# One level of Strassen for the feed-forward products, with weight sums made by POOL in HBM, and the value product of the attention turned round

## The edit

A product of matrices cut in two by two quarters is made from seven quarter products in place of eight, for gate, up and down. Five of the seven need a sum or difference of two weight quarters. POOL makes these during the attention: 192 half units, each a load of 1 MB float32, five two-input operations of 128x512 and a store of 640 KB bf16 to a new tensor in HBM. The feed-forward part then reads units of 128x1024, 1344 of them, into 16 slots: sums from that tensor, the other two quarters straight from the float32 weights with a cast. POOL also makes the five sums of the rows (128x4096 bf16 each). The products of gate and up stay in PSUM, three banks each, and DVE combines them between products; DVE also makes the sums of the gated values. The rows of the down product no longer stay on the chip for a whole block: 1024 columns of eight tiles are read from and stored to HBM at each of the 16 down sets. Feed-forward matmuls go from 12288 to 10752.

In the attention the exponentials become the weights, and 129 columns of values with a column of ones the moving operand: eight matmuls of 129 columns in a step in place of two of 512. The sum comes out as column 129, per row, so the 2048 ones matmuls and the 64 float32 spreads go. DVE scales by an inverse of 128 rows, and a DMA transposes each head's output. The exponentials have 6 slots in place of 18. The value product of the first stage is turned in the same way, so its transposes go.

```diff
+    ws_hbm = nc.dram_tensor("ws_hbm", [NPREP * 5 * 128, 1024], BF16, kind="Internal")
...
+            def prep_load(hu):
+                u, hf = divmod(hu, 2)
+                if hu >= 2:
+                    e.wait_ge(S["s_pp"], hu - 1)
+                e.dma_start(PRf[:, (hu % 2) * 2048:(hu % 2 + 1) * 2048],
+                            wp_h[u * 128:(u + 1) * 128, hf * 2048:(hf + 1) * 2048]
+                            ).then_inc(S["d_pi%d" % (hu % 2)], 16)
+
+            def prep(hu):
+                u, hf = divmod(hu, 2)
+                if hu + 1 < NHALF:
+                    prep_load(hu + 1)
+                e.wait_ge(S["d_pi%d" % (hu % 2)], 16 * (hu // 2 + 1))
+                if hu >= 2:
+                    e.wait_ge(S["d_po%d" % (hu % 2)], 16 * (hu // 2))
+                ops = GU_OPS if u % 24 < 16 else DN_OPS
+                for c in range(5):
+                    a, b, op = ops[c]
+                    ins = e.tensor_tensor(prep_out(hu, c), prep_in(hu, a), prep_in(hu, b), op)
+                ins.then_inc(S["s_pp"], 1)
+                e.wait_ge(S["s_pp"], hu + 1)
+                src = AP(PR, 8192 + (hu % 2) * 2560, [[13312, 128], [512, 5], [1, 512]])
+                dst = AP(ws_hbm, u * 5 * 131072 + hf * 512, [[1024, 128], [131072, 5], [1, 512]])
+                e.dma_start(dst, src).then_inc(S["d_po%d" % (hu % 2)], 16)
+
+            def xcombine(blk, c, hf):
+                a, z = hf * 2048, (hf + 1) * 2048
+                q11, q12 = xq(blk, 0, 0, a, z), xq(blk, 0, 1, a, z)
+                q21, q22 = xq(blk, 1, 0, a, z), xq(blk, 1, 1, a, z)
+                i0, i1, op = ((q11, q22, ALU.add), (q12, q22, ALU.subtract), (q21, q11, ALU.subtract),
+                              (q11, q12, ALU.add), (q21, q22, ALU.add))[c]
+                e.tensor_tensor(xcomb(c, a, z), i0, i1, op).then_inc(S["s_xc"], 1)
+
+            e.dma_start(PX[:, 16384:20480], wkv_h[:, :]).then_inc(S["d_wkv"], 16)
...
+            chunk(4)
+            prep_load(0)
+            for hu in range(0, 6):
+                prep(hu)
+            chunk(5)
+            chunk(6)
+            for hu in range(6, 14):
+                prep(hu)
+            chunk(7)
+            for hu in range(14, 28):
+                prep(hu)
             e.wait_ge(S["s_q"], 64)
             for j in range(4):
                 e.dma_start(WB[:, j * 8192:(j + 1) * 8192],
                             wo_h[j * 128:(j + 1) * 128, :]).then_inc(S["d_wo"], 16)
+            for hu in range(28, NHALF):
+                prep(hu)
+            e.wait_ge(S["d_po0"], 16 * (NHALF // 2))
+            e.wait_ge(S["d_po1"], 16 * (NHALF // 2))
+            e.wait_ge(S["d_y1T0"], 16 * 16)
+            e.wait_ge(S["d_y1T1"], 16 * 16)
+            for c in range(3):
+                for hf in range(2):
+                    xcombine(0, c, hf)
+            e.wait_ge(S["s_ho"], 64)
+            e.wait_ge(S["s_hy"], 64)
...
+                kind, what = unit_kind(n)
+                if kind == "combo":
+                    e.dma_start(unit(n, 0, 1024), ws_hbm[what * 128:(what + 1) * 128, :]
+                                ).then_inc(S["d_w%d" % s], 16)
+                else:
+                    u, quarter = what
+                    dst = AP(PX, s * 1024, [[20480, 128], [512, 2], [1, 512]])
+                    src = AP(wp_h, u * 128 * 4096 + quarter * 512, [[4096, 128], [2048, 2], [1, 512]])
+                    e.dma_start(dst, src).then_inc(S["d_w%d" % s], 16)
+                if n == 7:
+                    for c in (3, 4):
+                        for hf in range(2):
+                            xcombine(0, c, hf)
...
+            for n2 in range(14):
+                for p in range(4):
+                    e.wait_ge(S["s_e1"], 4 * n2 + p + 1)
+                    r_store(n2, p + 4)
+                for p in range(4):
+                    e.wait_ge(S["s_e7"], 4 * n2 + p + 1)
+                    r_store(n2, p)
+                for tt in range(8):
...
+                for tt in (0, 4, 1, 5, 2, 6, 3, 7):
+                    r_load(n2 + 1, tt)
...
-                for i in range(KT):
-                    mm = e.matmul(ho1[:, :], wkv(i, 1), xc(slot, i),
-                                  start=(i == 0), stop=(i == KT - 1))
+                for j in range(4):
+                    for i in range(KT):
+                        mm = e.matmul(oa1[:, j * 128:(j + 1) * 128],
+                                      xc(slot, i)[:, j * 128:(j + 1) * 128], wkv(i, 1),
+                                      start=(i == 0), stop=(i == KT - 1))
                 mm.then_inc(S["s_v"], 1)
...
             def pv(gp):
                 idx, p = divmod(gp, 16)
                 if p == 0 and idx >= 2:
-                    e.wait_ge(S["s_hoe"], idx - 1)
+                    e.wait_ge(S["s_ost"], idx - 1)
                 for sub in range(2):
                     t = 2 * p + sub
-                    mm = e.matmul(ho2[idx % 2][:, :], vn_ap(t), pt_ap(gp, sub),
-                                  start=(t == 0), stop=(t == 31))
+                    for g in range(3):
+                        mm = e.matmul(oa2[idx % 2][:, g * 130: g * 130 + 129],
+                                      ex(gp, sub * 512 + g * 128, sub * 512 + (g + 1) * 128), vn_ap(t),
+                                      start=(t == 0 and g == 0), stop=(t == 31), skip_group_check=True)
                 if p == 15:
                     mm.then_inc(S["s_ho"], 1)
-
-            def head_sums(idx):
-                if idx >= 1:
-                    e.wait_ge(S["s_rcp"], idx)
-                for r in range(8):
-                    for cg in range(4):
-                        t = r * 4 + cg
-                        mm = e.matmul(sm[32 * cg:32 * cg + 32, :], ONB[:, :],
-                                      pt_ap(idx * 16 + t // 2, t % 2),
-                                      start=(r == 0), stop=(r == 7),
-                                      tile_position=(0, 32 * cg))
-                mm.then_inc(S["s_sums"], 1)
-
-            def head_rep(idx):
-                e.wait_ge(S["s_src"], idx + 1)
-                e.matmul(sm[:, :], ONF[:, :], SR[:, :],
-                         start=True, stop=True).then_inc(S["s_rep"], 1)
+                if p == 2 and idx >= 1:
+                    e.wait_ge(S["s_ye"], idx)
+                for pp in ((), (), (0, 1, 2))[p] if p < 3 else (p,):
+                    for sub in range(2):
+                        t = 2 * pp + sub
+                        mm = e.matmul(oy[:, (idx % 2) * 130: (idx % 2) * 130 + 129],
+                                      ex(gp - p + pp, sub * 512 + 384, sub * 512 + 512), vn_ap(t),
+                                      start=(t == 0), stop=(t == 31), skip_group_check=True)
+                if p == 15:
+                    mm.then_inc(S["s_hy"], 1)
+                elif p >= 2:
+                    mm.then_inc(S["s_pv"], 1)
...
+            def gu_set(qq, s):
+                blk = qq // 4
+                st = qq * 16 + s
+                pair = st // 2
+                up = s % 2
+                k0 = 3 * up
+                ba, bb, bc = bank[k0], bank[k0 + 1], bank[k0 + 2]
+                for mi, m in enumerate(GU_ORDER):
+                    n = qq * NU + s * 7 + mi
+                    take(n)
+                    if m == 4:
+                        if pair >= 1:
+                            e.wait_ge(S["s_z2"], st - 1)
+                            e.wait_ge(S["s_g21" if up else "s_s21"], pair)
+                    elif m == 5:
+                        if pair >= 1:
+                            e.wait_ge(S["s_c22"], st - 1)
+                    elif m == 1:
+                        if pair >= 1:
+                            e.wait_ge(S["s_c11"], st - 1)
+                    elif m == 2:
+                        e.wait_ge(S["s_b1"], st + 1)
+                    elif m == 3:
+                        e.wait_ge(S["s_d"], st + 1)
+                    elif m == 7:
+                        e.wait_ge(S["s_z"], st + 1)
+                    else:
+                        e.wait_ge(S["s_g12" if up else "s_s12"], pair + 1)
+                    out = bb if m in (4, 2) else bc if m in (5, 3, 6) else ba
+                    for k in range(8):
+                        mm = e.matmul(out, unit(n, k * 128, (k + 1) * 128), xmov(blk, m, k),
+                                      start=(m in (4, 5, 1) and k == 0), stop=(k == 7),
+                                      skip_group_check=True)
+                    mm.then_inc(S["s_gu"], 1)
...
+            for qq in range(8):
+                for j in range(8):
+                    pair = qq * 8 + j
+                    g0, u0 = gu_done(qq, 2 * j, 0), gu_done(qq, 2 * j + 1, 0)
+                    e.wait_ge(S["s_gu"], g0)
+                    e.activation(DT[0], bank[1], AF.Copy).then_inc(S["s_b1"], 1)
+                    e.wait_ge(S["s_z2"], 2 * pair + 1)
+                    if pair >= 1:
+                        e.wait_ge(S["s_g21"], pair)
```

(186 more changed lines are left out.)

644 lines of the change are left out of this document (354 added, 290 removed).

## The computation

```python
def _L0_attn_ref(Q_input, Wq, Wk, Wv, Wo):
    H, HD = (16, 128)
    SCALE = 1.0 / np.sqrt(HD)
    b, s, _ = Q_input.shape
    Q = (Q_input @ Wq).reshape(b, s, H, HD)
    K = Q_input @ Wk
    V = Q_input @ Wv
    scores = jnp.einsum('bshd,btd->bhst', Q, K) * SCALE
    attn = jax.nn.softmax(scores, axis=-1)
    head_out = jnp.einsum('bhst,btd->bshd', attn, V)
    return head_out.reshape(b, s, H * HD) @ Wo

def _L0_ffn_ref(x, w_gate, w_up, w_down):
    gate = jnp.einsum('bsd,hd->bsh', x, w_gate)
    up = jnp.einsum('bsd,hd->bsh', x, w_up)
    gated = jax.nn.silu(gate) * up
    return jnp.einsum('bsh,dh->bsd', gated, w_down)

x = _layernorm(x + _L0_attn_ref(x, Wq, Wk, Wv, Wo), axis=-1)
x = _layernorm(x + _L0_ffn_ref(x, w_gate, w_up, w_down), axis=-1)
```

## The kernel as it stood

| | |
|---|---|
| time, median of 2 runs | 4319.19 us (4318.8 to 4319.57) |
| profiled execution, its own time and span of its slowest core | 4321.0 us, 4319.5 us (cores 4311.9 to 4319.5) |
| busy: PE, DVE, ACT, POOL | 4248.4, 942.1, 1213.6, 117.1 us |
| chain that ended last | PE 96% |
| exponentials, first to last start | 313.8 to 1561.0 us |
| first feed-forward matmul, end of the last one | 1638.57 us, about 4281 us |
| POOL, all it does | 225 instructions, all DMA issues, 117.1 us |
| DMA over the span | mean 75 GB/s; reload of rows, 1 MB each, eight together: 41.6 us to landing; store of rows, 1 MB: 5.1 us |
| longest waits of PE | 25.5 us for chunks of x, 9.2 us for DVE at the start of the feed-forward part |

### Its profile

How to read it: one execution, slowest core, us unless ns; L and a number is a source line. 1 busy time by engine, 2 the same in 40 slices (tenths; PEclk the granted TensorE clock), 3 DMA queues, 4 the chain that set the end, 5 groups by cost and what they waited for, 6 DMA issues and landing times.

```text
span 4319.5 us, 51618 instructions; the slowest of 8 cores (4311.9 to 4319.5 us)
## 1 busy us (share of the span) xinstructions
PE 4248.4 (98%) x20896; PEld 1884.0 (44%) x20896; DVE 942.1 (22%) x1354; ACT 1213.6 (28%) x1298; POOL 117.1 (3%) x225
## 2 busy tenths in 40 slices
PE   7999999999999999999999999999999999999997
PEld 3443334444444444444444444444444444444443
DVE  1212223333333442111011011023011111111113
ACT  0008888888888730000000000001000000000001
POOL 0000000000000000000000000000000000000000
PEclk9999999999999999999999999999999999999998
DMA  9333000020120147544433444436644344443343
GB/s 162 63 53 65 1 1 25 36 58 25 41 53 25 47 85 191 113 78 78 77 74 75 78 78 78 74 74 159 152 78 76 73 76 78 78 78 74 74 77 107
DMA packets 78535, 323.17 MB, mean 75 GB/s; under 512 B 39776, under 2 KB 39776, under 8 KB 41824
## 3 DMA queue, kind: packets, MB, share of 16 engines
q0 software_dynamic: 31824, 235.94, 30.2%
q1 hardware_dynamic: 46480, 83.93, 6.3%
HBM read 505.45 MB, written 41.94 MB: 127 GB/s over the span
## 4 chain that ended last, share of the span: by engine, by line
PE 96%; DMA 1%; DVE 1%; ACT 1%; SPq 1%; issue 0%; another core or an unknown queue 0%; ACTq 0%; DVEq 0%; POOL 0%; POOLq 0%
PE ho L289 10%; PE stB L333 5%; PE stA L333 5%; PE stA L390 5%; PE wop L395 5%; PE ho L390 5%; PE stB L390 5%; PE ho L395 5%; PE stA L395 5%; PE sm L390 5%; PE stB L395 5%; PE stA L413 5%; PE ho L413 5%; PE stB L413 5%; PE wop L320 4%; PE sm L300 3%
## 5 line engine op out<-in xcount | busy, mean ns | idle before, releaser
L289 PE MATMUL ho<-PX,KV 128*128 128x512 bf16 x2048 | 609.8, 379 | 0.2 <-ACT PX L430 0.2
L430 ACT ACTIVATE PX<-stA 128x1024 bf16<-128x1024 f32 x512 | 523.7, 1023 | 149.5 <-PE stA L333 133.8
L430 ACT ACTIVATE PX<-stB 128x1024 bf16<-128x1024 f32 x512 | 523.7, 1023 | 72.5 <-PE stB L333 54.8
L440 ACT ACTIVATE SR<-stA 128x512 f32<-128x512 f32 x64 | 38.2, 597 | 1054.2 <-PE stA L390 1054.2
L333 PE MATMUL stA<-QHY,KV 128*128 128x512 bf16 x1024 | 305.3, 380 | 3.7 <-ACT PX L430 2.4
L289 PEld LDWEIGHTS ho<-PX,KV 128*128 128x128 bf16 x2048 | 199.8, 98 | 243.7 <-issue 2.4
L333 PE MATMUL stB<-QHY,KV 128*128 128x512 bf16 x1024 | 304.8, 379 | 0.4
L320 PE MATMUL wop<-WB,QHY 128*128 128x512 bf16 x768 | 282.3, 380 | 0.0
L539 DVE RECIPROCAL RC<-sm 128x512 f32<-128x512 f32 x64 | 214.9, 3357 | 213.4 <-PE sm L308 213.4
L390 PE MATMUL stA<-QHY,PX 128*128 128x512 bf16 x1024 | 234.1, 382 | 9.2 <-DVE PX L566 9.2
L390 PE MATMUL stB<-QHY,PX 128*128 128x512 bf16 x1024 | 231.5, 379 | 0.0
(11 more groups left out here) (110 smaller groups left out, 3746.6 us busy)
## 6 DMA issues: line engine op xcount, KB each, us to landing
PX<-wf_h POOLq DMA_DIRECT2D x192, 1024.0 KB, 8.7
PX<-xt_h POOLq DMA_DIRECT2D x16, 1024.0 KB, 22.4
PX<-xn_h SPq DMA_DIRECT2D x16, 1024.0 KB, 6.7
y1f_hbm<-PX SPq DMA_DIRECT2D x16, 1024.0 KB, 5.1
WB<-y1f_hbm SPq DMA_DIRECT2D x16, 1024.0 KB, 41.6
y_h<-WB SPq DMA_DIRECT2D x16, 1024.0 KB, 9.8
WB<-wq_h POOLq DMA_DIRECT2D x8, 1024.0 KB, 49.5
WB<-wo_h POOLq DMA_DIRECT2D x4, 2048.0 KB, 41.0
```

The costliest lines, as they stand in the source:

```text
L289: mm = e.matmul(ho2[idx % 2][:, :], vn_ap(t), pt_ap(gp, sub), start=(t == 0), stop=(t == 31))
L430: e.activation(PX[:, (gp % PSLOT) * 1024:(gp % PSLOT + 1) * 1024], st2[p % 2][:, :], AF.Exp, scale=SCALE).then_inc(S["s_exp"], 1)
L440: e.activation(silub[pi % 2], bank[2 * (pi % 4)], AF.Silu).then_inc(S["s_silu"], 1)
```

## On the chip

The kernel now needs 7.8% more time.

The kernel with the change takes 4673.59 us in the median of 11 executions, the kernel before 4319.77 in the median of 10. In some executions of either kernel the cores of one half of the chip show a lower granted clock and take longer (up to 4950 and 5124 us), and the ratio leaves these out. It is 1.078, 95% interval 1.074 to 1.082: slower by 7.8%. The profiled execution took 4639.67 us, the span of its slowest core is 4637.9 us.

A forecast was written before the change was run, and what follows sets the result against it. TensorE's stream was taken to bound the kernel: 4319 - 331 (matmuls) - 115 (attention) + 140 (attention's gain lost, later start) + 40 (rows' round trips) = 4053 us; predicted 4055 us, range 3890 to 4270.

The forecast's parts named there:

- The sums end in time for a start near 1670 us: POOL's 192 half units, 4.5 to 9 us each, begun near 105 us, end before a feed-forward start near 1670 us.
- Fewer feed-forward matmuls, 331 us: Feed-forward part on TensorE: 1536 fewer matmuls at 0.216 us each save 331 us, if the combining keeps pace.
- DVE keeps pace with the combining: Gate and up products: DVE's 19 operations take 13.1 us of the 24.2 us that a pair's 112 matmuls last.
- The attention saves 115 us: Attention: 1024 steps take some 1130 us where the exponentials now span 1247, about 115 us saved.
- The strongest way to be slower: POOL needs 11 us a half unit, its 640-piece store dear to issue; start near 2270 us, about 4640 us; slower 0.11.

## Afterwards

### Why the prediction was wrong

The prediction was 4055 us, faster; the kernel takes 4674 us, slower by 7.8%. It is slower because POOL's weight sums end at 1917 us: with the row sums behind them the feed-forward part starts at 1967 us instead of 1639, and TensorE stands still for 320 us before it. With 184 of the 192 half units of sums left out the start is 1469 us and the time 4197 us, 2.9% faster than before the change. That is the main cause. The saving in the feed-forward part that should have stood against it was largely eaten by a second one, the round trips of the rows.

Against the span of the profiled execution, 4638 us, the forecast's sum of 4053 us is 585 us short. 304 of them are the start of the feed-forward part (1967 for a forecast 1664), 272 its length (2636 for 2364), 9 the end behind it.

- **The sums end in time for a start near 1670 us: wrong, by 300 us.** This is the step that failed first. Such a start leaves about 8 us for a half unit (an estimate: 192 of them from 105 us on end at 1641 us, and the row sums follow), which is what five operations of twice DVE's 0.69 us and two issues of 0.53 us add up to. A POOL operation took 1.27 us, inside the 0.69 to 1.4 us that were allowed. But the issue of a store in 640 pieces took 0.92 us, and POOL saw its last operation done only 0.57 us later, so that the work alone was 8.2 us. The sum held nothing for waits for loads, and there were 217 us of them. On average a half unit took 9.3 us, above the upper end of 9; the first operation came at 129 us, and the row sums took 50 us. At 9 us its own sum would have come to 1833 us and, with the row sums, to a start near 1880, which gives the upper bound of its range. The Trainium skill, GPSIMD Engine Reference, "Elementwise — side-by-side cycle accounting", leads to an estimate of 1.12 us for such an operation; the trace has 1.27.
- **Fewer feed-forward matmuls, 331 us: right as a price, and largely eaten by one mis-sized term.** The pace of 0.216 us held wherever TensorE had work. But the store and reload of the rows between two down sets was priced at 5 us each, 40 us in all. It measured 35 us each: with the weight sums left out in both kernels and seven of the eight round trips left out in one, the feed-forward part fell from 2688 to 2440 us. With the sums in place it fell from 2585 to 2640 us to 2384 to 2404, about 30 us each. The forecast divided the 41.6 us in which eight loads of 1 MB landed together by eight. But TensorE waits for the whole chain, the last store and then the loads: a store landed after 16 us and a load after 18 us (medians), one behind the other, against 13.8 us of other work. By the forecast's own row the eight loads of 512 KB alone would be an estimated 21 us. The other 120 us above 2320, where neither the sums nor the seven round trips are there, are 56 us of waits for single weight units, 27 us of waits for DVE, and 36 us in which TensorE had work but a granted clock of 0.98 on average (1.00 before). After a stop of TensorE of 20 us in the full kernel the clock was at its lower level, 1.2 GHz, for the next 8 us.
- **DVE keeps pace with the combining: right.** TensorE waited 4.9 us for it in the gate and up products, at 45% busy.
- **The attention saves 115 us: the steps were right, the saving did not come.** Four transposes of the first stage gave 0.057 us for a matmul of 128 columns with weights of its own, and six value matmuls in a row took 0.34 us, the same pace. Without the sums the steps took 1092 us, where 1130 was forecast and 1247 was the time before. With the sums they took 1271. The step that failed was an omission: nothing was charged for POOL's work beside DVE's. POOL held DVE's row normalisation up, a head's scaling stood behind it, and TensorE stopped 11 times for 13 us on average. POOL's operations without the transfers cost 112 us of the 180. The transfers with a fifth of the operations cost 79 us by another way, DVE's waits for the transposes of the heads, which the full kernel does not have. The loss did not count in the full kernel's time, as the sums end 333 us behind the last exponential. The Trainium skill, SBUF — State Buffer, "Who interferes with whom", says that a VectorE (DVE) instruction with two inputs in SBUF contends with a GpSimd (POOL) instruction that reads SBUF, that one in a two-port mode does so too, and that whoever issues first holds the shared pair of ports for the whole instruction while the other blocks fully. The trace agrees that DVE blocks: a one-column operation with two inputs in SBUF took 6.11 us and ended with POOL's burst, while the additions of 512 columns with one input from PSUM kept their 0.69 us. It differs in how long, mostly to the end of five POOL operations of 1.27 us and not of one.
- **The strongest way to be slower was named with the right cause and an oversized price.** It had 11 us for a half unit, a start near 2270 us and 4640 us in all. The half unit was 9.3 us and the start 1967, 303 us earlier. That the time came out near its figure is luck: the feed-forward part, which that sum still counted with its saving, was 272 us longer.

A faster engine for the additions would have helped less than it seems. With four of five operations left out and all transfers kept, a half unit still took 7.9 us, POOL waited 880 us for loads, and the start was 1695 us. The time was 4390 us, still above the kernel before. Leaving nearly all the transfers out and keeping all operations did more: the start was 1588 us, 51 us ahead of the kernel before. In the kernel with the change both stand in the way, 7.9 us a half unit with the transfers and a fifth of the operations, 8.2 us of POOL's own work, and 9.3 us together.

### What to carry to other kernels

Work that is moved onto an idle engine must be summed up to its end like any other path: every issue, every hand-over and the bytes, times the count, against the moment when the result is needed. Then look at what it slows on other engines, here DVE's normalisation in front of a scaling that TensorE waits for. Data that used to stay on the chip and now goes to HBM and back between two uses needs store plus load, one behind the other and under the new traffic, to fit into the work in between.

### What the runs showed of the hardware

- DVE and POOL: a DVE operation of one column took up to 7.0 us beside bursts of five POOL operations with transfers issued between, up to 1.3 us beside the same operations without transfers, and 0.16 us otherwise. In the full kernel 20 such operations ended within 0.03 us of the end of a burst, and nine took 1.1 us within one. With most sums left out, one took 5.4 us beside two POOL operations of 2048 columns, and ended with them. The cast of 2048 columns went from 1.23 us to a mean of 3.6 us between 600 and 1640 us. DVE's additions of 512 columns with one input from PSUM stayed at 0.69 us. What makes the difference between one POOL operation and five was not separated.
- POOL's two-input operation of 512 float32 columns takes 1.27 us, one of 2048 bf16 columns 4.05 us; DVE's of 512 float32 columns takes 0.69 us.
- POOL's issue of a DMA took 0.55 us for the load of 1 MB and 0.92 us for the store of 640 KB in 640 pieces.
- Matmuls of 129 columns with weights of their own keep a pace of 0.057 us, in long streams too: 1024 steps of eight of them, with scores and projection, ran in 1092 us at a granted clock of 1.00.
